# Causal self attention of one layer: heads as 32-row and 32-column tiles, one run of work per item

**Profile.** How to read it: one execution, slowest core, us unless ns; L and a number is a source line. 1 busy time by engine, 2 the same in 40 slices (tenths; PEclk the granted TensorE clock), 3 DMA queues, 4 the chain that set the end, 5 groups by cost and what they waited for, 6 DMA issues and landing times.

```text
span 1559.1 us, 38397 instructions
## 1 busy us (share of the span) xinstructions
PE 1425.8 (91%) x11646; PEld 1092.1 (70%) x11647; DVE 917.4 (59%) x2510; ACT 737.4 (47%) x2393; POOL 384.3 (25%) x900
## 2 busy tenths in 40 slices
PE   6999999985999499999999998999999998998999
PEld 4767667764998387778875666777777776676666
DVE  5899999973222477777750027878788885123200
ACT  3666666642443255555442126666666665211121
POOL 0112222220000555555420012433334332101000
PEclk9999999986999699999999999999999999999899
DMA  3111111243221000000310000000000000000000
GB/s 99 45 50 46 46 49 49 64 138 124 72 68 61 28 17 12 12 15 15 116 39 5 0 5 12 12 6 10 6 8 10 5 5 1 0 1 1 9 15 24
DMA packets 42771, 50.62 MB, mean 32 GB/s; under 512 B 4704, under 2 KB 36176, under 8 KB 42576
## 3 DMA queue, kind: packets, MB, share of 16 engines
q1 hardware_dynamic: 39056, 41.89, 8.5%
q0 software_dynamic: 3072, 7.34, 1.6%
q10 hardware_dynamic: 576, 0.52, 0.1%
HBM read 37.69 MB, written 12.06 MB: 32 GB/s over the span
## 4 chain that ended last, share of the span: by engine, by line
issue 37%; PE 36%; POOL 15%; DVE 8%; DMA 1%; POOLq 1%; SPq 1%; DVEq 1%; ACT 0%; ACTq 0%
PE psum L1398 7%; PE psum L1377 7%; PE psum L937 4%; PE psum L915 4%; PE psum L373 3%; PE psum L342 2%; DVE nmax L349 2%; DVE work L388 2%; PE psum L420 2%; POOL junk L226 2%; POOL work L1021 2%; POOL arena L1061 1%; POOL arena L1053 1%; PE psum L432 1%; POOL arena L1056 1%
## 5 line engine op out<-in xcount | busy, mean ns | idle before, releaser
L358 ACT ACTIVATE wa<-psum,nmax 112x375 f32<-112x375 f32 x512 | 286.7, 573 | 196.3 <-DVE nmax L349 178.2
L349 DVE TENSOR_REDUCE nmax<-psum 112x2 f32<-112x750 f32 x256 | 227.4, 930 | 42.3 <-PE psum L342 40.5
L373 PE MATMUL psum<-const,wa 112*125 112x112 f32 x1536 | 246.1, 284 | 3.5 <-DVE work L490 0.5
L373 PEld LDWEIGHTS psum<-const,wa 112*125 112x125 f32 x1536 | 201.1, 190 | 34.7 <-issue 22.7
L388 DVE COPY work<-psum 125x448 f32<-125x448 f32 x256 | 156.9, 614 | 4.4 <-PE psum L373 4.3
L1104 ACT ACTIVATE work<-psum,nmax 112x112 f32<-112x112 f32 x256 | 87.9, 365 | 93.4 <-DVE nmax L1095 93.4
L342 PE MATMUL psum<-work 32*112 32x375 f32 x1024 | 119.9, 521 | 7.1 <-ACT wa L358 3.6
L401 PEld LDWEIGHTS psum<-work 125*32 125x32 f32 x3072 | 70.0, 109 | 70.5 <-issue 55.5
L226 POOL TENSOR_TENSOR junk<-const 1x1 f32<-1x1 f32 x240 | 45.0, 187 | 283.0 <-DMA slots_y<-work 152.5
L1398 PE MATMUL psum<-arena 128*112 128x256 f32 x512 | 113.2, 380 | 0.8 <-ACT arena L1387 0.6
L1398 PEld LDWEIGHTS psum<-arena 128*112 128x112 f32 x512 | 90.0, 177 | 22.9 <-issue 2.3
(11 more groups left out here) (231 smaller groups left out, 2664.6 us busy)
## 6 DMA issues: line engine op xcount, KB each, us to landing
work<-slots_x SPq DMA_DIRECT2D x35, 128.0 KB, 2.0
slots_y<-work SPq DMA_DIRECT2D x35, 128.0 KB, 1.7
arena<-in_w1e SPq DMA_DIRECT2D x16, 256.0 KB, 2.7
arena<-in_w2e SPq DMA_DIRECT2D x16, 256.0 KB, 3.2
work<-in_ctxT SPq DMA_DIRECT2D x16, 187.5 KB, 2.3
work<-in_ctx SPq DMA_DIRECT2D x16, 187.5 KB
wa<-in_a_li SPq DMA_DIRECT2D x2, 1024.0 KB, 9.4
arena<-in_a_li SPq DMA_DIRECT2D x2, 1024.0 KB, 8.8
```

What stands on the lines that cost most here:

```text
L349: ve.tensor_reduce(nmax[:, 2 * p:2 * p + 2], psS[0:S, r:r + 2, 0:L], AX.X, ALU.max, negate=True).then_inc(self.mx.sem, 1)
L358: ae.activation(self.Pr[:, 2 * (p % 4) + i, :], psS[0:S, r, 0:L], ACT.Exp, bias=nmax[:, 2 * p + i:2 * p + i + 1], accum_out=sums[:, bass.d ...
L373: ins = te.transpose(bank[0:LK, i * S:(i + 1) * S], self.Pr[:, 4 * (g % 2) + r, kb * LK:(kb + 1) * LK], ident[0:S, 0:S])
```

**Timings so far.**

- median of 3 runs: 1558.64 us (1558.2 to 1560.13)
- the profiled execution's own time: 1560.98 us
- its span in the trace: 1559.1 us
- TensorE busy, whole span: 1425.8 us (91%)
- VectorE busy: 917.4 us (59%)
- ScalarE busy: 737.4 us (47%)
- GpSimd busy: 384.3 us (25%)
- first and last score matmul of the self attention: 534.3 and 806.4 us

**Reference program.**

```
x = _ln(xx, ln1_g, ln1_b)                      # xx is itself a normalized sum of the stage before
xn = _ln(x, lnx_g, lnx_b); yn = _ln(x, lny_g, lny_b)
q = jnp.einsum('bsc,hcd->bhsd', xn, wq)
k = jnp.einsum('btc,hcd->bhtd', yn, wk)
v = jnp.einsum('btc,hcd->bhtd', yn, wv)
a = jax.nn.softmax(jnp.einsum('bhsd,bhtd->bhst', q, k) * D ** (-0.5), axis=-1)
mask = (jnp.arange(t)[None, :] > jnp.arange(s)[:, None]).astype(a.dtype)
a = a * mask
o = jnp.einsum('bhst,bhtd->bhsd', a, v)
o = o.transpose(0, 2, 1, 3).reshape(x.shape[0], x.shape[1], H * D)
x_out = x + o @ li1_w + li1_b
```

**Change tried.** Queries are no longer spread into masked copies: `Q1` holds them once, and each head's scores are a matmul over its own 32 rows of `Q1` and `KT1`. All 16 heads' scores stand in PSUM banks 0 to 3 at once; two maxima of eight heads replace four of four. The values are now the weights (112 rows, 32 columns), the numerators move, and the output comes out transposed, one head per 32 columns of the array. The divisor has to be transposed as well: VectorE takes the reciprocals of the 16 sums spread to 512 columns, TensorE transposes them, ScalarE copies them. The other jobs of an item share three PSUM banks in a ring, the order on all engines is one run per item, and the norms run one item further ahead. The removed lines of the functions are those shown above; the diff is cut to the new ones, with `...` where lines are left out. An existing class that it now calls:

```diff
-        Qb, KT1, V1, Pr1, PT1, xh1, xTq, xTy, On1, OT1, y0, xb1, xh3, xs1 = carve(
-            work[:, 0:8960], (P, 4, 4, S), (P, 4, S), (S, 512), (S, 2, 4 * S), (S, 2, 4 * S), (S, C), (P, CB, S),
-            (P, CB, S), (S, 512), (P, 4, S), (S, C), (S, C), (S, C), (S, C))
+        Q1, KT1, V1, Pr1, PT1, xh1, xTq, xTy, OT1, Rs1, y0, xb1, xh3, xs1 = carve(
+            work[:, 0:8960], (P, 4, S), (P, 4, S), (S, 512), (S, 4, 4, S), (S, 4, 4, S), (S, C), (P, CB, S), (P, CB, S),
+            (P, 4, S), (P, 512), (S, C), (S, C), (S, C), (S, C))
+        RT1 = Rs1[:, 0:4 * S].rearrange("p (c s) -> p c s", c=4)
         nA, nB, nC, nD = Norm("nA", follows=n0), Norm("nB", follows=nr), Norm("nC"), Norm("nD")
         r1 = Residual("r1", nB, xb1, xs1, "ln1", "a1")
         c = lambda name, per=1, step=1: Counter(nc, "a1_" + name, per, step)
-        u_xt, u_xtv, u_qk, u_q, u_k, u_vp, u_v = c("xt"), c("xtv"), c("qk", 4), c("q", 4), c("k", 4), c("vp"), c("v")
-        u_s, u_mx, u_e, u_tr, u_pt, u_pv = (c(x, 4) for x in ("s", "mx", "e", "tr", "pt", "pv"))
-        u_rcp, u_on, u_ot, u_otv, u_li, u_xo, u_ht, u_htv = (c(x) for x in ("rcp", "on", "ot", "otv", "li", "xo", "ht", "htv"))
-
-        def u_scores(b, g):
-            te.wait_ge(*u_q(b, g + 1))
-            te.wait_ge(*u_k(b, g + 1))
-            if u_e.due(b, g + 1 - 2):
-                te.wait_ge(*u_e(b, g + 1 - 2))
-            for i in range(4):
-                ins = te.matmul(psS[0:S, g % 2, i * S:(i + 1) * S], Qb[:, g, i, :], KT1[:, g, :], start=True, stop=True)
+        u_xt, u_xtv, u_qp, u_q, u_kp, u_k, u_vp, u_v = c("xt"), c("xtv"), c("qp", 2), c("q", 2), c("kp"), c("k"), c("vp"), c("v")
+        u_s, u_mx, u_e, u_tr, u_pt, u_pv = c("s"), c("mx", 2), c("e", H), c("tr", 4), c("pt", 4), c("pv")
+        u_rcp, u_ro, u_rv, u_on, u_li, u_xo, u_ht, u_htv = (c(x) for x in ("rcp", "ro", "rv", "on", "li", "xo", "ht", "htv"))
...
+        def u_scores(b):
+            te.wait_ge(*u_q(b))
+            te.wait_ge(*u_k(b))
+            if u_e.due(b - 1):
+                te.wait_ge(*u_e(b - 1))
+            for c_ in range(4):
+                for r in range(4):
+                    ins = te.matmul(psS[0:S, r, c_ * S:(c_ + 1) * S], Q1[32 * r:32 * r + 32, c_, :],
+                                    KT1[32 * r:32 * r + 32, c_, :], start=True, stop=True)
             ins.then_inc(u_s.sem, 1)
+        def u_max(b, half):
+            ve.wait_ge(*u_s(b))
+            ve.tensor_reduce(nmax[:, 8 * half:8 * half + 8].rearrange("p (r c) -> p r c", r=2),
+                             psS[0:S, 2 * half:2 * half + 2, 0:4 * S].rearrange("p r (c s) -> p r c s", c=4),
                              AX.X, ALU.max, negate=True).then_inc(u_mx.sem, 1)
...
+        def u_exp(b, r):
+            ae.wait_ge(*u_mx(b, r // 2 + 1))
+            if u_tr.due(b - 1):
+                ae.wait_ge(*u_tr(b - 1))
+            for c_ in range(4):
+                ae.activation(Pr1[:, r, c_, :], psS[0:S, r, c_ * S:(c_ + 1) * S], ACT.Exp,
+                              bias=nmax[:, 4 * r + c_:4 * r + c_ + 1],
+                              accum_out=sums[:, bass.ds(b * H + 4 * c_ + r, 1)]).then_inc(u_e.sem, 1)
+        def u_transpose(b, r, bank):
+            te.wait_ge(*u_e(b, 4 * r + 4))
+            for c_ in range(4):
+                ins = te.transpose(bank[0:S, c_ * S:(c_ + 1) * S], Pr1[:, r, c_, :], ident[0:S, 0:S])
             ins.then_inc(u_tr.sem, 1)
+        def u_mask(b, r, bank):
+            ve.wait_ge(*u_tr(b, r + 1))
+            if u_pv.due(b - 1):
+                ve.wait_ge(*u_pv(b - 1))
+            ve.tensor_tensor(PT1[:, r, :, :], bank[0:S, 0:4 * S].rearrange("p (c s) -> p c s", c=4),
                              k["after"][0:S, :].unsqueeze(1).broadcast_to([S, 4, S]), ALU.mult).then_inc(u_pt.sem, 1)
...
+        def u_values(b):
+            te.wait_ge(*u_pt(b))
+            te.wait_ge(*u_v(b))
+            if u_on.due(b - 1):
+                te.wait_ge(*u_on(b - 1))
+            for c_ in range(4):
+                for r in range(4):
+                    at_ = P * c_ + 32 * r
+                    ins = te.matmul(psO[32 * r:32 * r + 32, c_ * S:(c_ + 1) * S], V1[:, at_:at_ + 32], PT1[:, r, c_, :],
+                                    start=True, stop=True)
             ins.then_inc(u_pv.sem, 1)
         def u_recip(b):
             ve.wait_ge(*u_e(b))
             if u_on.due(b - 1):
                 ve.wait_ge(*u_on(b - 1))
+            ve.reciprocal(Rs1[0:S, :].rearrange("p (h d) -> p h d", h=H),
+                          sums[:, bass.ds(b * H, H)].unsqueeze(2).broadcast_to([S, H, 32])).then_inc(u_rcp.sem, 1)
+        def u_rtr(b, bank):
+            te.wait_ge(*u_rcp(b))
+            transpose_blocks(Rs1[0:S, :], 4, S, bank).then_inc(u_ro.sem, 1)
+        def u_rcopy(b, bank):
+            ae.wait_ge(*u_ro(b))
+            ae.activation(RT1, psum_rows(4, S, bank), ACT.Copy).then_inc(u_rv.sem, 1)
         def u_divide(b):
+            ve.wait_ge(*u_rv(b))
             ve.wait_ge(*u_pv(b))
+            if u_li.due(b - 1):
+                ve.wait_ge(*u_li(b - 1))
+            ve.tensor_tensor(OT1, psO[:, 0:4 * S].rearrange("p (c s) -> p c s", c=4), RT1, ALU.mult).then_inc(u_on.sem, 1)
...
+        def project_rows(w, x, chunks, bank):
+            for i, g in enumerate(chunks):
+                for cb in range(CB):
+                    ins = te.matmul(bank[:, i * S:(i + 1) * S], w[:, cb, XH(g)], x[:, cb, :], start=cb == 0, stop=cb == CB - 1)
+            return ins
+        def u_qproj(b, half, bank):
             te.wait_ge(*u_xtv(b))
+            project_rows(wq1, xTq, (2 * half, 2 * half + 1), bank).then_inc(u_qp.sem, 1)
+        def u_kproj(b, bank):
+            te.wait_ge(*u_xtv(b))
+            project_rows(wk1, xTy, range(4), bank).then_inc(u_kp.sem, 1)
+        def u_qcopy(b, half, bank):
+            ve.wait_ge(*u_qp(b, half + 1))
+            if u_s.due(b - 1):
+                ve.wait_ge(*u_s(b - 1))
+            ve.tensor_scalar(Q1[:, 2 * half:2 * half + 2, :], psum_rows(2, S, bank), 32.0 ** -0.5,
+                             None, ALU.mult).then_inc(u_q.sem, 1)
+        def u_kcopy(b, bank):
+            ae.wait_ge(*u_kp(b))
+            if u_s.due(b - 1):
+                ae.wait_ge(*u_s(b - 1))
+            ae.activation(KT1, psum_rows(4, S, bank), ACT.Copy).then_inc(u_k.sem, 1)
...
+        ring1 = Ring(li=(-1, u_xo, 1), q0=(1, u_q, 1), t0=(0, u_pt, 1), q1=(1, u_q, 2), t1=(0, u_pt, 2), k=(1, u_k, 1),
+                     h=(-1, u_htv, 1), t2=(0, u_pt, 3), t3=(0, u_pt, 4), r=(0, u_rv, 1), v=(1, u_v, 1), x=(2, u_xtv, 1))
...
         def a1_tensor(it):
+            if has(it - 1):
+                u_values(it - 1)
+            if has(it):
+                u_scores(it)
+            if has(it - 1):
+                li1(it - 1, ring1.place("li", it - 1))
+            if has(it + 1):
+                u_qproj(it + 1, 0, ring1.place("q0", it + 1))
+            if has(it):
+                u_transpose(it, 0, ring1.place("t0", it))
+            if has(it + 1):
+                u_qproj(it + 1, 1, ring1.place("q1", it + 1))
+            if has(it):
+                u_transpose(it, 1, ring1.place("t1", it))
+            if has(it + 1):
+                u_kproj(it + 1, ring1.place("k", it + 1))
+            if has(it - 1):
+                transpose_h1(it - 1, ring1.place("h", it - 1))
+            if has(it):
+                u_transpose(it, 2, ring1.place("t2", it))
+            if has(it):
+                u_transpose(it, 3, ring1.place("t3", it))
+                u_rtr(it, ring1.place("r", it))
+            if has(it + 1):
+                u_vproj(it + 1, ring1.place("v", it + 1))
+            if has(it + 2):
+                u_xtr(it + 2, ring1.place("x", it + 2))
         def a1_scalar(it):
+            if has(it):
+                u_vcopy(it, ring1.bank("v"))
+                for r in range(4):
+                    u_exp(it, r)
+            if has(it + 1):
+                u_kcopy(it + 1, ring1.bank("k"))
+            if has(it - 1):
+                copy_h1(it - 1, ring1.bank("h"))
+            if has(it):
+                u_rcopy(it, ring1.bank("r"))
+            if has(it + 2):
+                u_xcopy(it + 2, ring1.bank("x"))
         def a1_vector(it):
+            if has(it + 3):
+                combine(it + 3)
+            if has(it - 1):
+                u_divide(it - 1)
+            if has(it):
+                u_max(it, 0)
+            if has(it + 3):
+                ve.wait_ge(*c_cmb(it + 3))
+                nA.statistics(it + 3, X[:, it + 3, :])
+            if has(it - 1):
+                add_li1(it - 1, ring1.bank("li"))
+            if has(it + 3):
+                if nB.c_xh.due(it + 2):
+                    ve.wait_ge(*nB.c_xh(it + 2))
+                nA.apply(it + 3, X[:, it + 3, :], y0)
+            if has(it):
+                u_max(it, 1)
+            if has(it + 1):
+                u_qcopy(it + 1, 0, ring1.bank("q0"))
+            if has(it):
```

(155 more changed lines are left out.)

**Forecast.** The prediction took TensorE as the self attention's bound before and VectorE after: about 14 us busy plus 2.5 to 3 of waits, a period near 16.7, 16 x 0.6 or about 9 us gained, so 1549 us, range 1516 to 1576.

**After the run.** Run time stayed within half a per cent, up by 0.28%.

| | before | after |
|---|---|---|
| median | 1558.64 us (9 runs, 1557.04 to 1562.27) | 1563.69 us (9 runs, 1559.72 to 1565.46) |
| TensorE busy, whole span | 1425.8 us | 1383.9 us |
| VectorE busy, whole span | 917.4 us | 939.2 us |

The ratio after to before is 1.0028, with a 95% interval of 1.0016 to 1.004: the kernel became 4 to 5 us slower. The profile after is of the fastest of the nine executions (1559.72 us, mean granted clock 0.95; the others had 0.944 to 0.949). It may therefore show a stage slightly better than that of the median run.

A forecast was written before the change was run, and what follows sets the result against it.

The forecast's parts named there:

- What TensorE saves: Self attention, scores and values on TensorE: about 37 us together instead of 61.8 + 59.0, freeing 84 us, 5.2 per item.
- VectorE would set the period: Self attention: with TensorE needing about 11 to 12 us of an item, VectorE, busy about 14 us, becomes the bound.
- The reciprocal: On VectorE, widened from 16 to 512 columns: about 5.8 ns a column, estimated at 3.1 us for 512.
- Waits and gaps: VectorE, per item: late norm roots from GpSimd and one single-buffered chain leave 2.5 to 3 us, so a period near 16.7.
- the likeliest case: Self attention: period near 16.7 us, about 9 us gained over 16 items, kernel at 1549 us; faster given chance 0.56.
- its case of a slower kernel: Reciprocal over 4 us, TensorE idle a quarter and clocked lower: period 18.5 us, kernel 1578 us; slower given chance 0.36.
- The period that it started from: Self attention before the change: 16 items in about 272 us, taken as 17.3 us each, VectorE busy 12.9 of it.
- Filling and draining about even: Ends of the self attention stage: filling and draining were to change the time by about nothing.
- TensorE's gain: Self attention: the 84 us freed on TensorE were to be mostly lost off the path.

**Why the prediction was wrong.**

**The measured outcome and its cause.** The change was forecast to gain 9 us (1549) and lost about 5 (1563.69 against 1558.64 us). The main cause is the reciprocal of the sums spread to 512 columns, which the change put on VectorE just where VectorE becomes the bound. It takes 3.35 us of an item's 17.4. With 16 reciprocals (0.25 us) and a copy to 512 columns (0.43 us) in its place, the same kernel took 1511.63 us, 52 us less, and was 3% faster than the kernel before. The reciprocal costs twice: about 2.7 us per item directly on VectorE, and through a wait of 2.8 us on TensorE that lowers its clock. In the middle of the stage an item took 17.9 us before the change and after it, 17.2 with the clock restored, and 14.55 with the reciprocal narrow.

**What TensorE saves: right.** The prediction put scores and values together at 37 us after the change, against 120.8 before, from the cost of the tiled groups elsewhere in the kernel. They took 16.9 + 18.2 = 35.1 us. All of TensorE's work was put at 11 to 12 us of an item, which was low: with the narrow reciprocal and the granted clock at 1.00 it was busy 12.5 us, and in the kernel after, partly at the lower clock, 199.63 / 250 x 17.4 = 13.9.

**VectorE would set the period: right.** VectorE's busy time in 250 us rose from 186.73 to 201.81 us and is now above TensorE's 199.63. That is 0.807 x 17.4 = 14.05 us per item, where 14 were forecast.

**The reciprocal: right within a tenth.** Estimated at 3.1 us, from 253 ns for 16 columns against 174 ns for a multiply of that shape, it measured 3.35. From the two measured sizes a column costs (3353 - 253) / 496 = 6.25 ns. The Trainium skill, page "VectorE: DVE Perf Modes", section "First, the fixed hardware budget", says that the reciprocal is an iterated divide with a repeat count of 8. An estimate by the clock of 0.96 GHz in that page's section "Specifications" would be 8 / 0.96 = 8.3 ns a column, or 4.3 us for 512. The trace does not agree on the size: 6.25 ns are 6 cycles of that clock, not 8.

**Waits and gaps: the step that failed.** The prediction put VectorE's waits at 2.5 to 3 us per item, for a period near 16.7. They were 17.4 - 14.05 = 3.4 us in the fastest run. Their kinds were named rightly: between 550 and 780 us VectorE waited 15.7 us in all for norms' roots from GpSimd, and 5.6 us for the values. What was left out of the likeliest case is that TensorE, off the critical path, would no longer run at full clock. The prediction kept the lower clock for its case of a slower kernel, together with a reciprocal of more than 4 us and a TensorE idle a quarter of the time. But 3.35 us, a fifth of idle time and one wait of 2.8 us before the transpose of the reciprocals were enough: the granted clock in the stage fell from 1.00 to 0.89, and the values' projection took up to 3.6 us instead of 1.95. In three of 13 items the weighing of the values ran at the lower clock too, and VectorE stood still for it for 1.1 to 1.3 us. Without such a wait an item of the middle still took 17.6 to 17.7 us, against 17.2 at full clock; there VectorE waits for the scores, and for the root of the norm behind them, for which it no longer waits when the clock is restored. With useless matmuls filling TensorE's wait (and a wait for the previous division before them), the clock was 1.00, the kernel took 1547.2 us and the period was 16.9 us, close to the forecast of 1549 and 16.7. So this term, 16.5 us between the medians, accounts for the 14.7 us between the forecast and the measurement.

**The period that it started from: a slip.** The prediction took 17.3 us an item from 272 us for 16 items, which would be 17.0. By the projection of the values the kernel before had 17.5, and a fall from there to 16.7 would have been about 13 us gained, not 9. The forecast came as near to 1547.2 as it did partly by luck: the period with the clock restored was 0.2 us above 16.7, and the starting point was 0.2 us too low.

**Filling and draining about even: right.** From the last expert matmul to the first feed-forward matmul the stage took 313.8 us before and 314.1 after, with 15 periods 1.2 us shorter in all, so that about 1.5 us were added at the ends.

**Where TensorE's gain went.** Of the 86 us that its scores and values no longer need, none reached the end. With the reciprocal narrow, 48 us did (1559.62 to 1511.63, on one chip), and TensorE was then busy 86% of the time with a period of 14.3 us. What bounds that kernel was not taken further: both engines have waits in it.

**What stays open.** Why the granted clock differs from run to run of the same kernel (0.944 to 0.95, and with it 1565.46 to 1559.72 us) was not looked into. No trace is of a run near the median of the kernel after, so its last 4 us (1559.72 to 1563.69) are not placed. Nor was it tried to have GpSimd spread the 16 reciprocals, as the cross attention does.

**What to carry to other kernels.**

Before an operation is widened to save a copy, look for its duration at two widths, or against a simple operation of the same small shape: a difference that is harmless at 16 columns (253 against 174 ns here) can be 3 us at 512. When a change takes work off the engine that was the bound, write down the waits that this engine will get, and check whether what stands behind each of them still arrives in time at half clock. Moving work into such a wait helped here only once what was left of the idle time no longer lowered the clock: the values' projection moved ahead gave nothing (1565.05 us), and 1550.47 us with useless matmuls in the waits that it left.

**What was not expected of the hardware.**

- Idle time of 2.83 us per item was enough to bring TensorE to the lower clock in an otherwise 80% busy stage, and in the reordered kernel two waits of 1.06 and 1.31 us with 0.6 us of work between them did it too (values 1.72 us instead of 0.97). Not each such wait does it: behind one of 2.63 us early in the stage the projection still took 1.95 us. With the useless matmuls in the old order a wait of 0.67 us was left at that place and one of 1.06 us some 6 us later, and the clock stayed at 1.00.
- Adding 2.3 us of useless matmuls per item made the kernel 16.5 us faster by the medians.
- A reciprocal on VectorE costs 6.25 ns a column, and the broadcast copy of 16 numbers to 512 columns in SBUF costs 0.43 us: narrow and then copied is five times cheaper than wide.
